# Splitting the second attention's first keys during the first attention, and scoring its batch 0 between the two groups of the adapters

## What was changed

The keys of batches 0 to 3 are loaded, and split by ScalarE and GpSimd, during the first attention, into raw buffers moved past that stage's memory. The norm of group 1 is cut into batch 0 alone and batches 1 to 3. The adapters add group 1's outputs, normalise it for the second attention, and then route group 2; TensorE stacks the queries and scores quad 0 of batch 0 ahead of group 2's outputs. Group 2's moments move behind batch 0's last `largest`, its scaling behind batch 1's. GpSimd's padding of the values moves ahead of the norms.

```diff
@@ Norm
-    PIECES = {3: ((0, 1, 2, 3), (4, 5, 6), (7,))}
+    PIECES = {2: ((0,), (1, 2, 3), (4, 5, 6, 7)), 3: ((0, 1, 2, 3), (4, 5, 6), (7,))}
@@ l0_attention, gpsimd
         for g in range(NG):
             norm.gpsimd(pool, g)
+        pool.wait_ge(norm.rstd, norm.piece_at(NG - 1))
+        for b in range(G):
+            m.early["keys_low"](pool, b)
@@ l0_attention, scalar
         gates(0, 1)
+        m.early["keys_high"](act, 0)
         for b in range(NB):
...
             if b + AHEAD < NB:
                 keys(b + AHEAD)
+            if b + 1 < G:
+                m.early["keys_high"](act, b + 1)
+        m.early["selectors"](act)
@@ first_adapters, scalar
         turn(0)
+        m.early["first_queries"](act)
         exponentials(1)
+        m.early["first_stacked"](act)
         turn(1)
@@ first_adapters, vector
         project(1)
+        queries_norm = m.early["queries_norm"]
+        query_rows = lambda b: m.xn_all[:, b, :]
+        outputs(0, (0,))
+        queries_norm.piece_moments(dve, 0)
+        outputs(0, (1, 2, 3))
+        next_head(dve)
+        queries_norm.piece_scale(dve, 0, query_rows)
+        queries_norm.piece_moments(dve, 1)
+        queries_norm.piece_scale(dve, 1, query_rows)
         route(1)
-        outputs(0)
-        next_moments(dve, 0)
-        next_head(dve)
+        m.early["first_largest"](dve)
         outputs(1)
@@ first_adapters, tensor
-        for g in range(NG):
-            outputs(g)
+        outputs(0)
+        m.early["first_scores"](pe)
+        outputs(1)
@@ l1_attention
-    k_raw = [m.work([P, QUADS, D]) for _ in range(2)]
...
+    assert m.used["f"] >= L0A_END
+    k_raw = [m.work([P, QUADS, D]) for _ in range(2)]
@@ l1_attention, sync
-        sp.wait_ge(m.x_done, m.x_at(0, NB))
-        keys(0)
-        keys(1)
+        for b in range(G):
+            keys(b)
         for b in range(NB):
-            if b + 2 < NB:
+            if G <= b + 2 < NB:
                 keys(b + 2)
@@ l1_attention, new functions (the split itself is as before, now without the wait for q_split)
+    def keys_low(pool, b):
+        pool.wait_ge(k_hi_ready, b + 1)
+        for a in range(2):
+            rows = slice(64 * a + 2 * HD, 64 * a + 3 * HD)
+            pool.tensor_tensor(k_stack[b % KRING][rows, :, :], k_raw[b % 2][rows, :, :], f(k_stack[b % KRING][rows, :, :]), ALU.subtract).then_inc(k_ready, 1)
+        pool.wait_ge(k_ready, 2 * b + 2)
+
+    def keys_high(act, b):
+        act.wait_ge(k_in[b % 2], 16 * (b // 2 + 1))
+        after(act, lowered, QUADS * (b - KRING + 1))
+        act.activation(k_stack[b % KRING][:, :, :], k_raw[b % 2][:, :, :], ACT.Copy).then_inc(k_hi_ready, 1)
+
+    def first_queries(act):
+        queries_high(act, 0)
+        queries_high(act, 1)
+
+    def first_scores(pe):
+        pe.wait_ge(sel_ready, 1)
+        stack(pe, 0)
+        score(pe, 0, 0)
@@ l1_attention, gpsimd
-        norm.gpsimd(pool, 0)
-        norm.gpsimd(pool, 1)
...
-        queries(0)
-        keys(0)
-        queries(1)
-        keys(1)
+        pool.wait_ge(m.x_done, m.x_at(0, NB))
         pool.memset(ones_pad[:, :, :], 0.0).then_inc(pads, 1)
...
-        for b in range(NB):
+        for b in range(RING):
             values(b)
+        norm.piece_gpsimd(pool, 0)
+        queries(0)
+        norm.piece_gpsimd(pool, 1)
+        for b in range(1, G):
+            queries(b)
+        norm.gpsimd(pool, 1)
+        for b in range(2, NB):
+            if b >= RING:
+                values(b)
             if b + 2 < NB:
                 queries(b + 2)
-                keys(b + 2)
+                pool.wait_ge(q_split, b + 3)
+                keys_low(pool, b + 2)
@@ l1_attention, vector
-        norm.vector(dve, 1, lambda j: m.xn_all[:, G + j, :])
...
-            if b < NB:
-                largest(b, 0)
+            if 0 < b < NB:
+                largest(dve, b, 0)
...
+            if b == 0:
+                norm.moments(dve, 1)
+            elif b == 1:
+                norm.scale(dve, 1, lambda j: m.xn_all[:, G + j, :])
@@ l1_attention, tensor
-        stack(0)
         for t in range(STEPS + LAG + 4):
             b, i = divmod(t, QUADS)
-            if b < NB:
-                score(b, i)
+            if 0 < t < STEPS:
+                score(pe, b, i)
```

More of the change, by code:

```diff
@@ L115 @@
 L1A_ARENA = 8000
+L0A_END = 16009
 HEAD_ONLY = 2984
@@ L661, in route, with outputs @@
                 dve.scalar_tensor_tensor(into, down, 0.0, spread, ALU.max, ALU.mult).then_inc(hidden_ready, 1)
-        def outputs(g):
-            for j in range(G):
+        def outputs(g, places=range(G)):
+            for j in places:
                 b = G * g + j
@@ L785, in sync, with selectors @@
                 sp.dma_start(f(q_stack[b % RING][row:row + 1, :, :]), f(lower[b % 2][4 * a:4 * a + 4, :])).then_inc(row_in, 16)
-    def gpsimd(pool):
-        norm.gpsimd(pool, 0)
-        norm.gpsimd(pool, 1)
[L791 to L797, removed]
+    def keys_low(pool, b):
[8 more added lines that the diff above has]
+        act.activation(k_stack[b % KRING][:, :, :], k_raw[b % 2][:, :, :], ACT.Copy).then_inc(k_hi_ready, 1)
+    def selectors(act):
+        act.wait_ge(sel_in, 32)
+        act.activation(sel[:, :, :, :], sel_raw[:, :, :, :], ACT.Copy).then_inc(sel_ready, 1)
+    def gpsimd(pool):
         def queries(b):
@@ L818, in gpsimd, with largest @@
             pool.memset(ones_pad[:, e, HD * e:HD * e + HD], 1.0).then_inc(pads, 1)
-        for b in range(NB):
+        for b in range(RING):
             values(b)
+        norm.piece_gpsimd(pool, 0)
[7 more added lines that the diff above has]
+                values(b)
             if b + 2 < NB:
                 queries(b + 2)
-                keys(b + 2)
+                pool.wait_ge(q_split, b + 3)
+                keys_low(pool, b + 2)
     def head(dve):
         dve.wait_ge(sel_ready, 1)
-        norm.scale(dve, 0, lambda j: m.xn_all[:, j, :])
+    def largest(dve, b, i):
+        q = ORDER[i]
+        dve.wait_ge(scored, QUADS * b + i + 1)
+        out = maxima[b % 2][:, :, :].rearrange("p c (a q) -> p q a c", a=2)
+        dve.reduce_max(out[:, q, :, :], by_head(score_banks[score_slot[i]]), AX_X).then_inc(max_ready, 1)
     def vector(dve, next_moments, next_head):
-        norm.vector(dve, 1, lambda j: m.xn_all[:, G + j, :])
         dve.wait_ge(sel_in, 32)
@@ L833, in vector @@
         m.wait_steps(dve)
[L835 to L839, removed]
         def lowering(b):
@@ L863, in vector @@
             if b < NB:
-                largest(b, 1)
+                largest(dve, b, 1)
             if b >= 3:
@@ L867, in vector @@
             if b < NB:
-                largest(b, 2)
+                largest(dve, b, 2)
             if b >= 3:
@@ L873, in vector @@
             if b < NB:
-                largest(b, 3)
+                largest(dve, b, 3)
+            if b == 0:
+                norm.moments(dve, 1)
+            elif b == 1:
+                norm.scale(dve, 1, lambda j: m.xn_all[:, G + j, :])
         following = m.early["norm"]
@@ L881, in vector, with queries_high, stacked @@
         add(NB - 1)
-    def scalar(act):
[L884 to L899, removed]
+    def queries_high(act, b):
+        act.wait_ge(norm.xn, norm.xn_at(b + 1))
+        act.activation(q_hi[:, b, :], m.xn_all[:, b, :], ACT.Copy).then_inc(q_hi_ready, 1)
+    def stacked(act, b):
+        act.wait_ge(q_raw, b + 1)
+        after(act, lowered, QUADS * (b - RING + 1))
+        act.activation(q_stack[b % RING][:, :, :], score_banks[0][:, :].rearrange("p (q n) -> p q n", q=QUADS), ACT.Copy).then_inc(q_stacked, 1)
+    def scalar(act):
         def exps(t):
@@ L915, in scalar @@
             if i == 1 and b + 2 < NB:
-                queries(b + 2)
+                queries_high(act, b + 2)
             if i == 2 and b + 1 < NB:
-                stack(b + 1)
-            if i == 3 and b + 2 < NB:
-                keys(b + 2)
+                stacked(act, b + 1)
+            if i == 3 and G <= b + 2 < NB:
+                keys_high(act, b + 2)
             if b == NB - 1 and i < 3:
                 m.early["high_part"](act, i)
-    def tensor(pe):
[L925 to L950, removed]
@@ new lines, in stack, with score @@
+    def stack(pe, b):
+        pe.wait_ge(q_split, b + 1)
+        after(pe, max_ready, QUADS * (b - 1) + 2)
+        for q in range(QUADS):
+            out = score_banks[0][:, q * D:(q + 1) * D]
+            pe.matmul(out, sel[:, 0, q, :], q_hi[:, b, :], start=True, stop=False)
+            mm = pe.matmul(out, sel[:, 1, q, :], q_lo[:, b, :], start=False, stop=True)
+        mm.then_inc(q_raw, 1)
+    def score(pe, b, i):
+        q = ORDER[i]
+        if i == 0:
+            pe.wait_ge(q_stacked, b + 1)
+            pe.wait_ge(k_ready, 2 * b + 2)
+        elif i == 2:
+            after(pe, lower_ready, b)
+        else:
+            pe.wait_ge(max_ready, QUADS * b + i)
+        out = by_head(score_banks[score_slot[i]])
+        for c in range(KC):
```

(10 more changed lines are left out.)

## What the kernel has to compute

```python
x = x + tanh(g_xattn[0]) * L0_attention(layernorm(x), ctx, ...)   # linear attention, 16 heads
x = x + tanh(g_ffn[0])   * L0_adapters(layernorm(x), ...)         # 8 experts of rank 16, top 2
x = x + tanh(g_xattn[1]) * L1_attention(layernorm(x), ctx, ctx)   # 8 heads over the features
# L1_attention, q, k, v of 128 features x 256 places, heads of 16 features:
qk = einsum('bhdq,bhdl->bhql', qh, kh) / sqrt(16)
ret = einsum('bhql,bhdl->bhdq', softmax(qk, axis=-1), vh)
# five more sublayers follow
```

## Baseline

| what | value |
|---|---|
| median of 3 runs | 491.33 us |
| profiled execution, its own time | 489.29 us |
| its span in the profile | 487.5 us |
| TensorE, VectorE, ScalarE, GpSimd busy | 84%, 69%, 43%, 32% |
| granted TensorE clock, 20 to 56 us (first attention) | 1.00 |
| the same, 56 to 85 us (its end, and the adapters) | 0.93 |
| the same, 85 to 105 us (norm, first scores) | 0.50 |
| the same, 105 to 120 us (second attention starts) | 0.67 |
| the same, 120 to 150 us (its steady loop) | 1.00 |
| TensorE busy in 85 to 105 us | 9.44 of 20 us |
| VectorE, GpSimd busy in 85 to 105 us | 15.48 and 18.12 of 20 us |

### One profiled run, no edit

The page is one execution under the profiler, slowest core; times in us unless marked ns, Lnnn a source line. Parts: engine busy times, 40 slices in busy tenths (PEclk is TensorE's granted clock), DMA queues, the critical chain, the costliest instruction groups (busy, mean ns, idle before and its releaser), DMA issues.

```text
span 487.5 us, 7113 instructions
## 1 busy us (share of the span) xinstructions
PE 410.5 (84%) x2604; PEld 311.8 (64%) x2604; DVE 336.1 (69%) x693; ACT 210.6 (43%) x357; POOL 156.9 (32%) x151
## 2 busy tenths in 40 slices
PE   4999766379999887999999989998989889937475
PEld 1556555255555455877999978887868767724454
DVE  1634878855888994347676677677683768695984
ACT  1443024136676655255666646655533323201111
POOL 1000110975765311133444545555530002015000
PEclk9999899557999998999999999999999999977579
DMA  8800020111222200112323523242100000000002
GB/s 252 275 0 3 0 87 1 43 45 45 53 82 67 68 1 1 43 46 65 108 87 93 201 65 85 69 122 74 32 5 1 0 2 0 0 1 0 0 20 68
DMA packets 16066, 26.93 MB, mean 55 GB/s; under 512 B 2400, under 2 KB 7072, under 8 KB 16032
## 3 DMA queue, kind: packets, MB, share of 16 engines
q1 hardware_dynamic: 16032, 26.48, 17.7%
HBM read 25.36 MB, written 1.05 MB: 54 GB/s over the span
## 4 chain that ended last, share of the span: by engine, by line
PE 46%; DVE 32%; issue 8%; ACT 7%; DMA 3%; POOL 2%; SPq 1%; DVEq 0%; ACTq 0%
PE banks L1055 6%; PE banks L1057 6%; PE banks L1056 6%; DVE arena_f L1298 5%; PE banks L447 3%; PE banks L1634 3%; PE banks L990 3%; PE banks L468 3%; DVE xn_all L202 2%; ACT arena_r L1245 2%; DVE xn_all L1043 2%; DVE arena_f L1804 2%; DVE arena_f L839 2%; DMA arena_r<-arena_r 2%; PE banks L949 2%
## 5 line engine op out<-in xcount | busy, mean ns | idle before, releaser
L1175 POOL TENSOR_TENSOR arena_r<-arena_f,arena_r 128x512 fp32r<-128x512 f32 x47 | 63.6, 1353 | 94.3 <-ACT arena_r L1193 94.2
L1301 DVE TENSOR_TENSOR arena_r<-arena_f,arena_r 128x512 fp32r<-128x512 f32 x44 | 46.5, 1056 | 33.5 <-ACT arena_r L1245 33.5
L1055 PE MATMUL banks<-xt_hi,arena_r 128*128 128x512 f32 x148 | 63.6, 429 | 5.5 <-DVE xt_lo L1614 2.1
L1055 PE MATMUL banks<-arena_r 128*128 128x256 f32 x200 | 57.4, 287 | 7.2 <-DVE arena_r L1301 5.8
L1057 PE MATMUL banks<-xt_hi,arena_r 128*128 128x512 f32 x148 | 59.0, 399 | 0.0
L1056 PE MATMUL banks<-xt_lo,arena_r 128*128 128x512 f32 x148 | 58.9, 398 | 0.0
L1057 PE MATMUL banks<-arena_r 128*128 128x256 f32 x200 | 56.5, 282 | 0.0
L1056 PE MATMUL banks<-arena_r 128*128 128x256 f32 x200 | 56.5, 282 | 0.0
L839 DVE TENSOR_REDUCE arena_f<-banks 128x4 f32<-128x1024 f32 x32 | 38.6, 1214 | 17.2 <-PE banks L949 17.0
L1298 DVE TENSOR_TENSOR arena_f<-arena_f 128x512 f32<-128x512 f32 x44 | 38.3, 870 | 16.7 <-ACT arena_f L1240 16.7
L1055 PEld LDWEIGHTS banks<-arena_r 128*128 128x128 f32 x200 | 38.0, 190 | 11.9 <-DVE arena_r L1301 8.8
(11 more groups left out here) (239 smaller groups left out, 823.9 us busy)
## 6 DMA issues: line engine op xcount, KB each, us to landing
arena_f<-in_l1f_w SPq DMA_DIRECT2D x47, 256.0 KB, 2.6
arena_f<-in_l1a_k SPq DMA_DIRECT2D x8, 512.0 KB, 3.6
arena_f<-in_l2f_w SPq DMA_DIRECT2D x6, 384.0 KB, 3.5
CT<-in_ctx_t SPq DMA_DIRECT2D x2, 512.0 KB, 5.6
X<-in_x SPq DMA_DIRECT2D x2, 512.0 KB, 7.6
CN<-in_ctx SPq DMA_DIRECT2D x1, 1024.0 KB, 10.9
out_x<-X SPq DMA_DIRECT2D x2, 512.0 KB, 4.0
arena_f<-in_l0a_w SPq DMA_DIRECT2D x1, 768.0 KB, 7.7
```

Source lines behind the costliest of these rows:

```text
L1055: pe.matmul(out, ll, rh, start=start, stop=False, skip_group_check=True)
L1175: pool.tensor_tensor(self.w_lo[load % self.PARTS][:, :], self.w[load % self.WRING][:, :], f(self.w_hi[load % self.PARTS][:, :]), ALU.subtr ...
L1301: dve.tensor_tensor(self.quarter(self.h_lo, i), self.quarter(self.gated, i), f(self.quarter(self.h_hi, i)), ALU.subtract).then_inc(self.h_ ...
```

## Timing with the edit

Slower: a run takes 1.0% more time than it did.

The changed kernel is slower: 496.84 us (median of 4, 495.72 to 497.16) against 490.53 us for the kernel before on the same chip (median of 4; 491.33 was that of the first three). The ratio is 1.0103, 95% interval 1.0066 to 1.0141. The profiled execution took 495.72 us, its span is 493.9 us against 487.5.

The account below looks back on a forecast made before the run. The prediction took the stretch between the two attentions to be bound by a serial chain through VectorE, GpSimd and TensorE. Its sum was 491.3 - 3 - 0.5 + 1, about 488.8 us, range 481.5 to 495.

Parts of the forecast that it names:

- The charge for the first attention: First attention: the splits of keys 0 to 3 moved there cost 1 us, as VectorE can stand behind a GpSimd subtraction.
- slack from busy shares: First attention: TensorE busy 5.00 of 5 us and VectorE 2.93, so mostly slack for the moved splits.
- The gain of 3 us: Between the attentions: first lowering near 99.3 instead of 102.26 us, 3 us earlier, most of which survives the later batch loop.
- The half microsecond of gain from the clock: TensorE's clock: shorter holes may end the slow stretch earlier, or it reaches the output matmuls; 0.5 us gain on average.
- The prediction's own way to slower: Half clock before output matmuls (+3.6 us), group 2 holding VectorE, first attention 5 us late: about 497 us; slower, chance 0.17.

## Review

### Why the prediction was wrong

The forecast was 488.8 us in 481.5 to 495; measured were 496.84.

**The main cause was not in the sum: the padding.** The change also moves GpSimd's clearing of the value tiles and three value copies from behind the first keys to the start of the adapters, where they lie on VectorE's scaling of group 2. The prediction has no term for it. In the trace of the changed kernel the scaling grew from 2.01 to 3.50 us, TensorE waited 1.73 us for it instead of 0.73, and the projection behind it ran at half clock, 3.99 instead of 2.12 us. With nothing changed but that this block waits for the scaling, the kernel took 490.38 us, a ratio to before of 0.9965 instead of 1.0103: 1.4%, or 6.8 us of 491. With the subtractions of the first keys cut short, the same step of the padding is worth 1.0% (0.9870 against 0.9971). The changed kernel itself was timed only four times, all between 495.72 and 497.16 us.

**The charge for the first attention, 1 us, was 3.5 to 4.7 us.** GpSimd's subtractions for the low parts of keys 0 to 3 were moved there. Cutting them from 1024 to 8 columns, with the padding late, saved 0.85% (4.2 us; 4.1 by the medians) in the old order of the adapters and 0.95% (4.7 us; 3.5 by the medians) in the new; in the changed kernel's trace the first attention's last addition comes 3.3 us later than before. The step that failed was to read slack from busy shares (TensorE 5.00 of 5 us, VectorE 2.93). The prediction knew that VectorE can stand behind a subtraction, but didn't look at which operations would: the two operations that make the query features of group 2, 1.28 us before, took 5.39, and the outputs and the attention of the next batches come after them in VectorE's order. A share says how much work there is, not how late one operation may be.

**The gain of 3 us, for the early keys and the new order together, was not too high.** The prediction put the first lowering (the negated maxima of batch 0) at 99.3 instead of 102.26 us. Without the two charges, that is with the padding late and the subtractions short, it came at 99.69 us, and the kernel, which leaves out most of the low parts of keys 0 to 3, took 1.3% (6.4 us; 5.0 by the medians) less than before. Part of that is the place of the half clock: this kernel's first attention ended 1.2 us earlier than before the change (last addition at 60.67 us; 61.90), where the last outputs had run at half clock. The new order by itself, batch 0's norm and score ahead of group 2's outputs, is worth 2.7 us here and 2.3 with full subtractions (2.2 and 2.8 by the medians).

**The half microsecond of gain from the clock did not come.** In the changed kernel's trace TensorE was at 0.50 at 75 to 80 us, where it was at 1.00 before, and the first half of group 2's outputs ran at half clock as well, about 1.06 instead of 0.59 us for each pair. The prediction's own way to slower (half clock on the outputs, 3.6 us; VectorE held up; 5 us in the first attention; 497 us in all) was given 0.17. It had the time nearly right and the first attention's loss too, but the outputs took only 1.6 us longer in all, and the padding is not in it: that its total fits is in part luck.

The steps from the kernel before to the changed one, each timed against the kernel before: early keys with the old order of the adapters and late padding 1.0011, the new order added 0.9965, the early padding added 1.0103.

What stays open is how 1.5 us of padding become 5 to 7. The traces show some 3.7 of them by the first lowering (107.31 us; 103.35 with late padding; 0.3 of the difference was there before the adapters), and a difference in the clock: from 54 to 82 us the mean granted clock was 0.82 in both traced kernels with early padding, where TensorE fell to half clock twice, and 0.94 or 0.88 in the kernel before and the five with late padding, where it fell once. That the second fall comes from TensorE's longer wait for the scaling is argued, not shown: the run that was to make such a wait by doing the scaling twice had none in its trace. Nor does half clock on the projection of group 2 alone make the loss: with late padding and short subtractions that projection took 3.79 us, and the kernel 486.75.

The times of one kernel speak for the clock too: the changed kernel with short subtractions took 486.45 to 489.20 us at a mean clock of 0.937 to 0.94 and 491.77 to 492.54 us at 0.923 to 0.926, with the same instructions. Against it, with late padding alone the longer times are not those of the lower clock (493.00 and 493.13 us at 0.941, 489.81 to 490.40 us at 0.933). What decides on which matmuls the half clock falls was not found. The Trainium skill (TensorE: Matmul & The Clock Gate, Part 1) states that what the gate watches is not tied to the start of the kernel, so that the place of a change differs from run to run; the two sets of times fit that, and no run here tests it.

### What to carry to other kernels

Before work is moved to an idle engine, list the other engine's operations beside its new place and ask of each where its inputs lie, not how busy the engine is. A small block that a change moves in passing (here clearing and copies of about 3.5 us) belongs in the sum like the large one. Where a change moves TensorE's stretches at half clock, time it over several executions and look at their clocks: one trace shows one place of the slow stretch.

### What the runs showed of the hardware

VectorE operations that take two tensors from SBUF were held up by a GpSimd subtraction, to about the end of the one that was running: 0.42 us became 2.55 and 1.83, two of 0.64 became 5.39. Beside the same subtractions, an operation with one input from PSUM kept its 0.41 us, and a reciprocal from SBUF to SBUF its 0.25. The Trainium skill (SBUF — State Buffer, Who interferes with whom) says that two SBUF inputs contend with a GpSimd instruction that reads SBUF, and that the later one waits for the whole instruction; the trace agrees, with 5.39 us beside GpSimd's 5.10. It also says that a `tensor_scalar` can run in a mode that takes two ports, and that it then contends with GpSimd. The scaling took 1.37 us with GpSimd idle, 2.01 with its first microsecond under GpSimd's clearing, and 3.50 with clearing and copies throughout; whether it ran in that mode, no run here shows.

One kernel, the changed one with short subtractions, had two sets of times, 2.6 us apart at the nearest and 6.1 at the farthest, split by the mean granted clock. No such split by the clock shows in the ten executions with late padding alone.
